# A two-layer graph network over a dense 8192 x 8192 matrix: the first tile taken in pieces behind products of zeros, the last row finished by chunks, and stores issued in front of a later row's powers

## The chip, the cores and the metric

The kernel runs on one core of a Trainium2 chip. The metric is the device time of one execution in microseconds (us). The engines are TensorE (PE, with its weight loads as PEld), VectorE (DVE), ScalarE (ACT), GpSimd (POOL) and SyncE (SP), which only issues transfers. Transfers that POOL issues have a queue of their own beside SP's.

## The reference

```
def layernorm(x): return (x - mean(x)) / sqrt(var(x) + 1e-5)       # over the 128 features

neigh = adj @ x                                                    # adj 8192 x 8192, x 8192 x 128, fp32
x = layernorm(x + x @ W_self.T + neigh @ W_neigh.T + b0)
A = adj + eye(8192)
dinv = where(A.sum(1) > 0, A.sum(1) ** -0.5, 0)
x = layernorm(x + relu(dinv[:, None] * A * dinv[None, :] @ (x @ W1.T + b1)))
```

## The kernel before

The matrix is cut into 16 x 16 tiles of 512 x 512 (`NB = 16`, `MB = 512`), each loaded as 128 partitions x 2048 fp32, 1 MB. Both layers multiply by it. `STEPS` lists 416 tile loads in order: kinds F and D serve layer 0 (D serves layer 1 as well, with the same load), L and X serve layer 1 alone. The last 64 steps, kind X, end the rows of layer 1: rows 0, 1 and 2 end close together (after their 8th, 10th and 12th tile), then one row every four tiles.

A product of fp32 quality is made of three fp32r products. ACT rounds the tile into `a_hi` (L221, `round_tile`), DVE subtracts for `a_lo` (L344, `rest_of_tile`), and PE multiplies `a_hi` by the low and the high part of the small operand (L586, `high`, eight products of 512 columns) and `a_lo` by the high part (L592, `low`, four). `raw` has room for four tiles (`RAW = 4`): SP waits for the `a_lo` of the tile four before and issues the next load (L192). The small operand of layer 0 is z = x @ (centred W_neigh), made block by block: SP loads a block of x (L184), `project_x` multiplies it (L579), `round_z` (ACT, L210) and `rest_of_z` (DVE, L305) split it. Before, three blocks are made ahead of the first tile, and one behind each tile of row 0 after that. The order on each engine is the order of the Python loops over `t`, in which a helper is called for the rows that ended so many steps ago.

The end of a row of layer 1 goes through these steps: `add_low` (DVE, L400) adds stored low parts to the sum, `project_row` (PE, L622) multiplies by W1, `relu` (ACT, L256, four chunks of 128), `residual` (DVE, L413) adds x1 into one of three buffers `h2`, `measure_last` (DVE, L350 bn_stats and L353 bn_aggr), `powers_last` (POOL, L522 to L529, with pow at L526), `finish` (ACT, L264, four chunks) and `store_y` (POOL, L534; the last row's by SP, L201). `residual(row)` waits until the store of row - 3, which used the same buffer, has landed. POOL calls `powers_last` for the row that ended four steps ago and then `store_y` for the row that ended eight steps ago:

```
                for row in ended1(t - 4):
                    powers_last(row)
                for row in ended1(t - 8):
                    if row < NB - 1:
                        store_y(row)
```

## Time and profile before

| | |
|---|---|
| median of 3 runs | 1489.99 us (1488.79, 1489.99, 1495.3) |
| the profiled execution | 1488.27 us |
| its span in the trace | 1486.5 us |
| PE busy | 98% of the span |
| DVE, ACT, POOL busy | 72%, 59%, 18% |
| from HBM | 452.99 MB read, 17.83 MB written, 317 GB/s over the span |

Times in the trace count from the start of the span. A row of a timeline gives the start, the duration, the engine, the line and the operation, output before input, and in brackets how long the engine had been idle and for whom it waited. In the name of a tile its buffer number is left out: `acc` is `acc0` or `acc1`, `h`, `x` and `low_own` are the three buffers of `h2` in the last part. Each PE product is recorded with its latency, so records of products that follow one another overlap: 512 columns are recorded as 0.39 us and follow at 0.23. A busy PE is therefore not yet a PE at its best pace.

### The profile page before, as it was taken

The numbers are of one execution on the slowest core, as the hardware profiler recorded it, in microseconds if no ns is written. First come the engines' busy times: TensorE is split into PE (matmuls) and PEld (weight loads), VectorE is DVE, ScalarE is ACT, GpSimd is POOL, SyncE is SP. The second block draws the span as 40 slices with busy tenths as digits, with TensorE's granted clock in tenths as the row PEclk, the third lists the DMA queues.
The fourth block names the chain that finished last, engine by engine and source line by source line (L and its number), as shares of the span: only waits on it lengthen the run. The fifth ranks groups of instructions, "written<-read, shape, count | busy, mean of one in ns | idle before, by whom it ended". The sixth has DMA issues, their size and how long they took to land.

```text
span 1486.5 us, 16469 instructions
## 1 busy us (share of the span) xinstructions
PE 1458.8 (98%) x6498; PEld 1196.4 (80%) x6498; DVE 1074.6 (72%) x906; ACT 879.9 (59%) x621; POOL 270.1 (18%) x269
## 2 busy tenths in 40 slices
PE   7999999999999999999999999999999999999996
PEld 6877778888888888888888888888888888777875
DVE  5888887778686758567585756756755755789997
ACT  5667665656565546455464544544544544677886
POOL 0013111202020202020020200200200231344554
PEclk9999999999999999999999999999999999999999
DMA  9999999889998978789797888887887899998995
GB/s 361 337 363 365 368 376 345 331 326 338 325 348 302 347 273 324 284 269 337 272 343 263 299 276 265 298 289 262 295 287 262 292 390 339 343 352 330 382 356 193
DMA packets 73629, 472.16 MB, mean 318 GB/s; under 512 B 8928, under 2 KB 9568, under 8 KB 20304
## 3 DMA queue, kind: packets, MB, share of 16 engines
q1 hardware_dynamic: 62880, 440.76, 80.4%
q0 software_dynamic: 10672, 30.35, 6.4%
q8 instruction: 51, 0.84, 0.2%
q14 instruction: 26, 0.21, 0.0%
HBM read 452.99 MB, written 17.83 MB: 317 GB/s over the span
## 4 chain that ended last, share of the span: by engine, by line
PE 85%; DVE 5%; DMA 5%; ACT 2%; issue 2%; POOL 0%; SPq 0%; ACTq 0%; DVEq 0%
PE acc L586 30%; PE acc L592 15%; PE own L586 13%; PE late L586 12%; PE own L592 7%; PE late L592 6%; DMA raw<-tiles 4%; DVE a_lo L344 4%; ACT a_hi L221 2%; PE acc L600 1%; PE late L622 1%; DVE stats L350 1%; DMA out<-h 1%; PE late L579 0%; DMA x<-x_t 0%
## 5 line engine op out<-in xcount | busy, mean ns | idle before, releaser
L344 DVE TENSOR_TENSOR a_lo<-raw,a_hi 128x2048 fp32r<-128x2048 f32 x416 | 950.0, 2289 | 381.3 <-ACT a_hi L221 378.4
L221 ACT ACTIVATE a_hi<-raw 128x2048 fp32r<-128x2048 f32 x416 | 797.8, 1918 | 578.0 <-PE own L586 245.2
L586 PE MATMUL acc<-a_hi,z_lo 128*128 128x512 f32 x1024 | 405.8, 396 | 2.6 <-ACT a_hi L221 2.6
L586 PE MATMUL acc<-a_hi,z_hi 128*128 128x512 f32 x1024 | 399.6, 390 | 0.0
L592 PE MATMUL acc<-a_lo,z_hi 128*128 128x512 f32 x1024 | 277.1, 392 | 1.4 <-DVE a_lo L344 1.2
L592 PEld LDWEIGHTS acc<-a_lo,z_hi 128*128 128x128 f32 x1024 | 191.2, 188 | 47.4 <-DVE a_lo L344 8.1
L586 PEld LDWEIGHTS acc<-a_hi,z_lo 128*128 128x128 f32 x1024 | 192.5, 188 | 45.4 <-issue 4.8
L586 PEld LDWEIGHTS acc<-a_hi,z_hi 128*128 128x128 f32 x1024 | 192.6, 188 | 41.1 <-issue 1.9
L586 PE MATMUL own<-a_hi,g_lo 128*128 128x512 f32 x464 | 181.0, 390 | 0.0
L586 PE MATMUL own<-a_hi,g_hi 128*128 128x512 f32 x464 | 180.6, 389 | 0.0
L586 PE MATMUL late<-a_hi,g_lo 128*128 128x512 f32 x384 | 152.8, 398 | 0.0
L586 PE MATMUL late<-a_hi,g_hi 128*128 128x512 f32 x384 | 149.5, 389 | 0.0
L592 PE MATMUL own<-a_lo,g_hi 128*128 128x512 f32 x464 | 125.3, 392 | 6.3 <-DVE a_lo L344 6.3
L592 PEld LDWEIGHTS own<-a_lo,g_hi 128*128 128x128 f32 x464 | 87.4, 189 | 25.5 <-DVE a_lo L344 7.5
L592 PE MATMUL late<-a_lo,g_hi 128*128 128x512 f32 x384 | 102.7, 389 | 0.0
L586 PEld LDWEIGHTS own<-a_hi,g_hi 128*128 128x128 f32 x464 | 87.1, 188 | 18.0
L586 PEld LDWEIGHTS own<-a_hi,g_lo 128*128 128x128 f32 x464 | 87.1, 188 | 18.0
L586 PEld LDWEIGHTS late<-a_hi,g_lo 128*128 128x128 f32 x384 | 72.1, 188 | 16.7 <-issue 1.9
L586 PEld LDWEIGHTS late<-a_hi,g_hi 128*128 128x128 f32 x384 | 72.1, 188 | 16.7 <-issue 1.9
L592 PEld LDWEIGHTS late<-a_lo,g_hi 128*128 128x128 f32 x384 | 72.1, 188 | 15.1
L499 POOL DMA_DIRECT2D low_spill<-raw x20 | 17.6, 879 | 359.1 <-DVE raw L388 359.1
L586 PE MATMUL acc<-a_hi,g_lo 128*128 128x512 f32 x176 | 69.9, 397 | 0.0
(104 smaller groups left out, 823.5 us busy)
## 6 DMA issues: line engine op xcount, KB each, us to landing
raw<-tiles SPq DMA_DIRECT2D x416, 1024.0 KB, 6.2
low_spill<-raw POOLq DMA_DIRECT2D x24, 256.0 KB, 6.1
wide<-x_t POOLq DMA_DIRECT2D x16, 256.0 KB, 6.4
x_spill<-x POOLq DMA_DIRECT2D x16, 256.0 KB, 6.3
z_lo<-low_spill POOLq DMA_DIRECT2D x16, 256.0 KB, 8.0
z_hi<-x_spill POOLq DMA_DIRECT2D x15, 256.0 KB, 6.3
low_spill<-low_own POOLq DMA_DIRECT2D x12, 256.0 KB, 5.9
out<-h POOLq DMA_DIRECT2D x5, 256.0 KB, 6.8
```

Of the source, the lines that this page charges most:

```text
L221: nc.scalar.activation(a_hi[:, t % 2, :, :], raw[:, n * TILE:(n + 1) * TILE].rearrange("p (c m) -> p c m", c=KC), ACT.Copy).then_inc(s_hi, 1)
L344: nc.vector.tensor_tensor(a_lo[:, t % 2, :, :], raw[:, n * TILE:(n + 1) * TILE].rearrange("p (c m) -> p c m", c=KC), a_hi[:, t % 2, :, :]. ...
L350: done = nc.vector.bn_stats(stats[:, c, :], from_h[:, c, :])
L499: pool.dma_start(low_spill[row, :, :], low_late, accum_op=ALU.add).then_inc(s_latest, 16)
L586: done = nc.tensor.matmul(bank[:, :], part[:, c, :], a_hi[:, t % 2, c, :], start=first and c == 0 and part is lo, stop=False)
L592: done = nc.tensor.matmul(bank[:, :], hi[:, c, :], a_lo[:, t % 2, c, :], start=False, stop=final and c == KC - 1)
L600: nc.tensor.matmul(acc[row % 2][:, :], ws_t[:, :], wide[:, :], start=False, stop=True).then_inc(s_row, 1)
L622: done = nc.tensor.matmul(ps_out[row % 2][:, c, :], sum_t[row % 2][:, c * P:(c + 1) * P], w1c[:, :], start=True, stop=True)
```

## The change

Six things are changed.

1. SP loads the first tile as four transfers of 256 KB, each with its own semaphore, and the blocks of x one by one in front of the tile of the same number.
2. ACT and DVE split the first tile in four pieces behind z block 0 alone; PE multiplies each piece when it is there (`first_tile`), and z blocks 1 and 2 are made behind the first tile's high and low products.
3. DVE fills a part of `g_hi` with zeros; PE multiplies it into `acc1` six times before block 0 of x and four times behind it (`keep_busy`).
4. POOL calls `store_y` ahead of `powers_last` in each step.
5. The last row is summed, multiplied, passed through relu and added by chunks of 128 columns, each with a semaphore; each chunk's product has a PSUM bank of its own (`last_row`, `project_last`, `relu_last`).
6. The last row's two small operations and the final scaling move from POOL and ACT to DVE (only the pow stays on POOL), and its store is issued in two halves.

```diff
             for t, (_, row, col) in enumerate(STEPS):
+                if 0 < t < NB:
+                    load_x(t)
                 if t >= RAW:
                     sp.wait_ge(s_lo, t - RAW + 1)
                 n = t % RAW
-                sp.dma_start(raw[:, n * TILE:(n + 1) * TILE], tiles[row * NB + col, :, :]).then_inc(s_raw[n], 16)
                 if t == 0:
-                    load_x(1)
-                    load_x(2)
-                elif t + 2 < NB:
-                    load_x(t + 2)
+                    for c in range(KC):
+                        sp.dma_start(raw[:, c * MB:(c + 1) * MB], tiles[0, :, c * MB:(c + 1) * MB]
+                                     ).then_inc(s_chunk[c], 16)
...
+            half = KC // 2
+            for c in (0, half):
+                sp.wait_ge(s_yhalf, c // half + 1)
+                sp.dma_start(out_v[NB - 1, :, c:c + half, :], h2[(NB - 1) % 3][:, c:c + half, :]).then_inc(s_ylast, 16)
...
+            def round_first():
+                for c in range(KC):
+                    act.wait_ge(s_chunk[c], 16)
+                    done = nc.scalar.activation(a_hi[:, 0, c, :], raw[:, c * MB:(c + 1) * MB], ACT.Copy)
+                    done.then_inc(s_hi0 if c < KC - 1 else s_hi, 1)
...
+            def relu_last():
+                act.wait_ge(s_res, NB - 1)
+                for c in range(KC):
+                    act.wait_ge(s_pjc, c + 1)
+                    k = (NB - 1) * KC + c
+                    nc.scalar.activation(relu_v[:, c, :], last_out[c][:, 0:F], ACT.Relu, scale=dinv[:, k:k + 1]
+                                         ).then_inc(s_reluc, 1)
...
+            nc.vector.memset(g_hi[:, NB - 1, :, :].bitcast(fp32), 0.0).then_inc(s_warm, 1)
             dve.wait_ge(s_wnld, 16)
...
+            def last_row():
+                row, n = NB - 1, (NB - 1) % 3
+                dve.wait_ge(s_lofree, END1[row] + 1)
+                dve.wait_ge(s_pj, row - 1)
+                for c in range(KC):
+                    at = slice(c * P, (c + 1) * P)
+                    nc.vector.tensor_tensor(sum_t[row % 2][:, at], last_sum[n][:, at], low_back[:, row, at], ALU.add
+                                            ).then_inc(s_sumc, 1)
+                dve.wait_ge(s_yst[n], 16 * (row // 3))
+                for c in range(KC):
+                    dve.wait_ge(s_reluc, c + 1)
+                    nc.vector.tensor_tensor(h2[n][:, c, :], relu_v[:, c, :], x1_back[:, row, c, :], ALU.add
+                                            ).then_inc(s_resc, 1)
+                    if c > 0:
+                        dve.wait_ge(s_resc, c)
+                        nc.vector.bn_stats(stats[:, c - 1, :], h2[n][:, c - 1, :])
+                dve.wait_ge(s_resc, KC)
+                step_done(nc.vector.bn_stats(stats[:, KC - 1, :], h2[n][:, KC - 1, :]), START + NB + row + 1)
+                for c in range(KC):
+                    done = nc.vector.bn_aggr(mean_var2[:, n, c, :], stats[:, c, :])
+                step_done(done, START + NB + row + 2)
+                dve.wait_ge(s_rstd2, row)
+                nc.vector.tensor_scalar(pow_in2[:, :], mean_var2[:, n, :, 1], EPS, None, ALU.add).then_inc(s_stat2, 1)
+                dve.wait_ge(s_rstd2, row + 1)
+                for c in range(KC):
+                    done = nc.vector.tensor_scalar(h2[n][:, c, :], h2[n][:, c, :], mean_var2[:, n, c, 0:1],
+                                                   rstd2[:, n, c:c + 1], ALU.subtract, ALU.mult)
+                    if c % 2 == 1:
+                        done.then_inc(s_yhalf, 1)
...
+            def power_of_last():
+                pool.wait_ge(s_stat2, NB)
+                nc.gpsimd.tensor_tensor(rstd2[:, (NB - 1) % 3, :], pow_in2[:, :], minus_half[:, 0:KC], ALU.pow
+                                        ).then_inc(s_rstd2, 1)
...
-                for row in ended1(t - 4):
-                    powers_last(row)
+                if t == COUNT + 3:
+                    power_of_last()
                 for row in ended1(t - 8):
                     if row < NB - 1:
                         store_y(row)
+                for row in ended1(t - 4):
+                    if row < NB - 1:
+                        powers_last(row)
...
+            def keep_busy(times):
+                zeros = g_hi[:, NB - 1, :, :]
+                for _ in range(times):
+                    nc.tensor.matmul(acc1[:, :], zeros[:, 0, :], zeros.rearrange("p c f -> p (c f)"),
+                                     start=True, stop=True)
...
+            def first_tile():
+                pe.wait_ge(s_z, 1)
+                for c in range(KC):
+                    if c < KC - 1:
+                        pe.wait_ge(s_hi0, c + 1)
+                    else:
+                        pe.wait_ge(s_hi, 1)
+                    for part in (z_lo, z_hi):
+                        done = nc.tensor.matmul(acc0[:, :], part[:, 0, c, :], a_hi[:, 0, c, :],
+                                                start=c == 0 and part is z_lo, stop=False)
+                done.then_inc(s_hifree, 1)
+                project_x(1)
+                pe.wait_ge(s_lo, 1)
+                low(acc0, 0, z_hi[:, 0, :, :], False).then_inc(s_lofree, 1)
...
-            for j in range(AHEAD):
-                project_x(j)
-            for t in range(COUNT + 2):
+            pe.wait_ge(s_warm, 1)
+            keep_busy(6)
+            pe.wait_ge(s_wn, 1)
+            project_x(0)
+            keep_busy(4)
+            first_tile()
+            project_x(2)
+            for t in range(1, COUNT + 2):
```

The change moves instructions at three places. The first is the start of PE's program. Before, three blocks of x (L579) stand ahead of the first tile:

```order
L579 MATMUL late<-wn_t,h 128x128 [waits x_staged0,wn_shifted]
L579 MATMUL late<-wn_t,h 128x128 x3
L579 MATMUL late<-wn_t,x 128x128 [waits x_staged1]
L579 MATMUL late<-wn_t,x 128x128 x3
L579 MATMUL ps_tr<-wn_t,low_own 128x128 [waits x_staged2]
L579 MATMUL ps_tr<-wn_t,low_own 128x128 x3
L586 MATMUL acc<-a_hi,z_lo 128x512 [waits a_hi_ready,z_ready]
```

In the changed kernel one block stands there, between products of zeros (L661, from `g_hi`), and the tile's products wait piece by piece:

```order
L661 MATMUL acc<-g_hi 128x512 [waits zeros_ready]
L661 MATMUL acc<-g_hi 128x512 x5
L669 MATMUL late<-wn_t,h 128x128 [waits x_staged0,wn_shifted]
L669 MATMUL late<-wn_t,h 128x128 x3
L661 MATMUL acc<-g_hi 128x512 x4
L724 MATMUL acc<-a_hi,z_lo 128x512 [waits first_tile_chunks_a_hi_ready,z_ready]
L724 MATMUL acc<-a_hi,z_hi 128x512
L724 MATMUL acc<-a_hi,z_lo 128x512 [waits first_tile_chunks_a_hi_ready]
```

Blocks 1 and 2 of x have moved behind the first tile's high and low products.

The second is POOL's program where rows 0 to 3 of the last part end. Each row's powers are four operations (before L522 to L529, in the change L600 to L607); `h`, `x`, `low_own` are the buffers of rows 0, 1 and 2. Before, behind the powers of row 1:

```order
L522 TENSOR_TENSOR pow_in<-mean_var,eps 128x4 [waits last_stats_ready]
L523 TENSOR_TENSOR shift<-mean_var,minus_one 128x4
L526 TENSOR_TENSOR rstd<-pow_in,minus_half 128x4 [waits pool_step]
L529 TENSOR_TENSOR shift<-shift,rstd 128x4 [waits pool_step]
L534 DMA out<-h 128x4x128 [waits y_ready]
L534 DMA out<-x 128x4x128 [waits y_ready]
```

In the changed kernel, at the same place:

```order
L617 DMA out<-h 128x4x128 [waits y_ready]
L600 TENSOR_TENSOR pow_in<-mean_var,eps 128x4 [waits last_stats_ready]
L601 TENSOR_TENSOR shift<-mean_var,minus_one 128x4
L604 TENSOR_TENSOR rstd<-pow_in,minus_half 128x4 [waits pool_step]
L607 TENSOR_TENSOR shift<-shift,rstd 128x4 [waits pool_step]
L617 DMA out<-x 128x4x128 [waits y_ready]
```

The store of row 0 has moved in front of the powers of row 2.

The third is the end of DVE's program, from the sum of the last row on. Before:

```order
L400 TENSOR_TENSOR wide<-acc,z_lo 128x512 [waits row_projected,last_low_back,a_lo_multiplied]
L413 TENSOR_TENSOR h<-raw,z_hi 128x512 [waits y_stored0,relu_ready]
L350 BN_STATS stats<-h 128x6 [waits residual_added]
L350 BN_STATS stats<-h 128x6 x3
L353 BN_AGGR mean_var<-stats 128x2 [waits dve_step]
L353 BN_AGGR mean_var<-stats 128x2 x3
```

In the changed kernel, from the first residual on:

```order
L472 TENSOR_TENSOR h<-raw,z_hi 128x128 [waits last_row_relu_chunk,y_stored0]
L472 TENSOR_TENSOR h<-raw,z_hi 128x128 [waits last_row_relu_chunk]
L476 BN_STATS stats<-h 128x6 [waits last_row_residual_chunk]
L472 TENSOR_TENSOR h<-raw,z_hi 128x128 [waits last_row_relu_chunk]
L476 BN_STATS stats<-h 128x6 [waits last_row_residual_chunk]
L472 TENSOR_TENSOR h<-raw,z_hi 128x128 [waits last_row_relu_chunk]
L476 BN_STATS stats<-h 128x6 [waits last_row_residual_chunk]
L478 BN_STATS stats<-h 128x6 [waits last_row_residual_chunk]
L480 BN_AGGR mean_var<-stats 128x2 [waits dve_step]
L480 BN_AGGR mean_var<-stats 128x2 x3
L483 TENSOR_SCALAR pow_in<-mean_var 128x4 [waits last_powers_ready,dve_step]
L486 TENSOR_SCALAR h<-h,mean_var,rstd 128x128 [waits last_powers_ready]
```

Sums, residuals and statistics are in quarters, and the scaling of the last row, which was ACT's, has come to DVE.

## Rows read from the trace of the kernel before

**Rows 1.** The page, part 1: busy us, share of the span, instructions.

```profile
PE 1458.8 (98%) x6498; PEld 1196.4 (80%) x6498; DVE 1074.6 (72%) x906; ACT 879.9 (59%) x621; POOL 270.1 (18%) x269
```

**Rows 2.** Timeline, 0 to 24: start us, us, engine, operation, [idle before].

```profile
4.18 2.05 PE L579 MATMUL late<-wn_t,h 128*128 128x128 f32 x8 [4.18 <-DMA h<-x_t]
...
6.89 0.69 DVE L305 TENSOR_TENSOR z_lo<-late,z_hi 128x508 fp32r<-128x508 f32 x1 [3.74 <-ACT z_hi L210]
...
7.81 2.07 PE L579 MATMUL late<-wn_t,x 128*128 128x128 f32 x8 [1.58 <-DMA x<-x_t]
...
14.16 0.47 PE L586 MATMUL acc<-a_hi,z_lo 128*128 128x512 f32 x1 [2.57 <-ACT a_hi L221]
...
18.58 1.05 PE L579 MATMUL own<-wn_t,raw 128*128 128x128 f32 x8
...
19.39 0.47 PE L586 MATMUL acc<-a_hi,z_lo 128*128 128x512 f32 x1
...
23.04 0.48 PE L586 MATMUL acc<-a_hi,z_lo 128*128 128x512 f32 x1
```

**Rows 3.** Windows: busy us by engine, granted clock, DMA share, GB/s.

```profile
8.00:12.00 4.00, 3.59 (x16) 3.29 (x16) 0.69 (x1) 0.97 (x2) 0.10 (x1) 1.00 1.02 426
...
16.00:20.00 4.00, 4.00 (x18) 3.31 (x18) 3.35 (x3) 2.25 (x2) 0.00 (x0) 0.69 0.86 288
...
60.00:80.00 20.00, 20.00 (x94) 16.31 (x93) 16.60 (x22) 13.29 (x10) 1.23 (x3) 1.00 0.86 322
...
180.00:200.00 20.00, 19.58 (x84) 15.27 (x83) 16.82 (x14) 12.62 (x8) 1.49 (x3) 1.00 0.97 370
...
1338.00:1342.00 4.00, 2.17 (x5) 1.78 (x6) 3.97 (x10) 1.91 (x1) 0.94 (x1) 0.68 0.28 84
```

**Rows 4.** Timelines, 1318 to 1340 and the end, one engine a row.

```profile
1318.73 1.63 ACT L264 ACTIVATE h<-h,shift,rstd 128x128 f32<-128x128 f32 x4
...
1323.36 0.20 POOL L529 TENSOR_TENSOR shift<-shift,rstd 128x4 f32<-128x4 f32 x1
...
1328.91 2.29 DVE L344 TENSOR_TENSOR a_lo<-raw,a_hi 128x2048 fp32r<-128x2048 f32 x1 [0.32 <-ACT a_hi L221]
...
1331.67 1.63 ACT L264 ACTIVATE low_own<-low_own,shift,rstd 128x128 f32<-128x128 f32 x4
...
1336.89 0.69 DVE L413 TENSOR_TENSOR h<-raw,z_hi 128x512 f32<-128x512 f32 x1 [5.68 <-DMA out<-h]
...
1339.83 2.08 PE L592 MATMUL own<-a_lo,g_hi 128*128 128x512 f32 x4 [4.63 <-DVE a_lo L344]
...
1482.76 0.40 SPq L201 DMA_DIRECT2D out<-h  x1
```

**Rows 5.** The chain that ended last: start us, us, what.

```profile
1328.59 8.20 DMA out<-h
...
1474.10 0.70 DVE wide L400
...
1476.04 1.15 ACT raw L256 x4
...
1477.95 0.88 DVE stats L350 x4
...
1479.74 1.04 POOL rstd L526
```

**Rows 6.** Waits, 100 to 216: us in total, times, longest us.

```profile
ACT a_hi L221 <- DMA raw<-tiles: 30.1, 29, 2.2
```

**Rows 7.** Line 192 (tile loads), issued 62 to 85.

```profile
DMA to landing us min/median/max: 4.8/4.9/6.0
```

**Rows 8.** DMA issues, 1470 to the end: KB each, us to landing.

```profile
out<-low_own POOLq DMA_DIRECT2D x1, 256.0 KB, 2.8
...
out<-h SPq DMA_DIRECT2D x1, 256.0 KB, 2.3
```

**Rows 9.** Lines by form, VectorE: xcount | busy us, mean ns.

```profile
L380 DVE TENSOR_SCALAR x<-h,mean_var,pow_out 128x128 f32<-128x128 f32 x64 | 17.8, 342 | 0.0
```

More of the change, by code:

```diff
@@ L21 @@
 STAGED = 4
-AHEAD = 3
 LAST = F - 1
@@ L68, in two_layers, with loads @@
     out_v = out.rearrange("(i c p) f -> i p c f", c=KC, p=P)
+    def loads(t):
+        return t // RAW + (t % RAW > 0)
     def ended0(t):
@@ L147, in two_layers @@
         last_sum = [acc0, own, acc1]
+        last_out = [late1, ps_tr, own, acc1]
         ps_out = [chunked(t[:, :]) for t in late]
         tr_v = chunked(ps_tr[:, :])
+        s_warm = sem("zeros_ready")
+        s_chunk = [sem(f"first_tile_chunk{c}_loaded") for c in range(KC)]
+        s_hi0 = sem("first_tile_chunks_a_hi_ready")
         s_wnld, s_wn = sem("wn_loaded"), sem("wn_shifted")
@@ L266, in finish @@
                 done.then_inc(s_y, 1)
-            for j in range(AHEAD):
-                round_z(j)
-            for t in range(COUNT + 9):
+            round_z(0)
+            round_first()
+            round_z(1)
+            for t in range(1, COUNT + 9):
                 if t < COUNT:
                     round_tile(t)
-                if 2 <= t and t + 1 < NB:
+                if t + 1 < NB:
                     round_z(t + 1)
@@ L281, in _ @@
                 for row in ended1(t - 3):
-                    relu(row)
+                    if row < NB - 1:
+                        relu(row)
+                    else:
+                        relu_last()
                 for row in scaled(t - 1):
@@ L285, in _ @@
                 for row in ended1(t - 8):
-                    finish(row)
+                    if row < NB - 1:
+                        finish(row)
         @block.vector
@@ L417, in measure_last @@
                 statistics(h2[row % 3], mean_var2[:, row % 3, :, :], START + NB + row + 1, s_stat2)
[L419 to L421 removed]
+            def last_row():
[27 more added lines that the diff above has]
+                        done.then_inc(s_yhalf, 1)
+            rest_of_z(0)
+            rest_of_first()
+            rest_of_z(1)
+            for t in range(1, COUNT + 5):
                 if t < COUNT:
@@ L425, in _ @@
                     add_one(t + 2)
-                if 2 <= t and t + 1 < NB:
+                if t + 1 < NB:
                     rest_of_z(t + 1)
@@ L434, in _ @@
                 for row in ended1(t - 1):
-                    add_low(row)
+                    if row < NB - 1:
+                        add_low(row)
                 for n in grouped(t - 2):
@@ L440, in _ @@
                 for row in ended1(t - 3):
-                    residual(row)
+                    if row < NB - 1:
+                        residual(row)
                 for row in ended1(t - 4):
-                    measure_last(row)
+                    if row < NB - 1:
+                        measure_last(row)
                 for row in scaled(t):
@@ L624, in project_row, with project_last @@
                 done.then_inc(s_pj, 1)
+            def first_tile():
+                pe.wait_ge(s_z, 1)
+                for c in range(KC):
+                    if c < KC - 1:
+                        pe.wait_ge(s_hi0, c + 1)
+                    else:
+                        pe.wait_ge(s_hi, 1)
[6 more added lines that the diff above has]
+                low(acc0, 0, z_hi[:, 0, :, :], False).then_inc(s_lofree, 1)
+            def project_last():
+                pe.wait_ge(s_relu, NB - 2)
+                pe.wait_ge(s_acc, NB - 1)
+                for c in range(KC):
+                    pe.wait_ge(s_sumc, c + 1)
+                    nc.tensor.matmul(last_out[c][:, 0:F], sum_t[(NB - 1) % 2][:, c * P:(c + 1) * P], w1c[:, :],
+                                     start=True, stop=True).then_inc(s_pjc, 1)
             def layer0_tile(t, row, col, double):
-                if t in (0, END0[row - 1] + 1, END0[row - 1] + 2) and row >= 2:
+                if t in (END0[row - 1] + 1, END0[row - 1] + 2) and row >= 2:
                     pe.wait_ge(s_oa, row - 1)
@@ L634, in layer0_tile @@
                 opens = STEPS[t - 1][1] != row and STEPS[t][2] == SB * (row // SB)
-                done = high(acc[row % 2], t, *z, opens or t == 0)
+                done = high(acc[row % 2], t, *z, opens)
                 if double:
@@ L697, in _ @@
                 for row in ended1(t - 1):
-                    project_row(row)
+                    if row < NB - 1:
+                        project_row(row)
+                    else:
+                        project_last()
 def kernel(x, adj, L0_gnn_W, L0_gnn_b, L1_gnn_W, L1_gnn_b):
```

32 lines of the change are left out of this document (19 added, 13 removed).

## The prediction

> **What bounds the kernel now.** I read the page first: TensorE is busy for 98% of the span [rows 1], so only places where it waits, or where its products are slow, can give much. There are three kinds. The first is the start: the timeline of TensorE shows the first product of a tile at 14.16 us, the first of tile 1 at 19.39 [rows 2]. From tile 1 on a tile of row 0 takes 3.63 (19.39 to 23.04 is 3.65). In the windows the granted clock is 0.69 between 16 and 20 us [rows 3]: part of the first tile ran at 1.2 GHz, after TensorE had been idle for 2.57 us ahead of 14.16. The four x products at 7.81 took 2.07 and those at 18.58 took 1.05 [rows 2], so they ran at 1.2 GHz too, whatever the record of the clock (1.00) says there. The second is a single stop late in the kernel: in the timeline of VectorE the residual of row 3 of the last part stood 5.68 us for a store, and TensorE stood 4.63 us for the VectorE work behind it [rows 4], and the clock was 0.68 in that window [rows 3]. The third is the chain behind the last tile: TensorE's last product of it ends at 1474.08, where the chain goes over to VectorE's sum [rows 5], and the span at 1486.5.
>
> Between start and stop there is one more limit that the change does not touch. From 100 to 216 us ScalarE waited 29 times, 30.1 us in total, for tiles from HBM [rows 6]; the DMA share in such a stretch is 0.97, in 60 to 80 it is 0.86 [rows 3]. There the loads set the pace. This decides whether an earlier start lasts.
>
> **Start.** Loads of x block 0 and of tile 0 keep their places in SP's queue, in front of x block 1, so x 0 is multiplied from 4.18 and x 1 can be from 7.81, as now. Six products of zeros stand ahead: VectorE's memset of 512 columns I put at 0.6, since a subtraction of 508 takes 0.69 [rows 2]; six products of 512 columns at 1.2 GHz are 6 x 0.43 = 2.6 us, and 3.1 at most (four slow ones took 2.08 [rows 4]). They end near 4.0, before x 0 is there, so they cost nothing; if they end 0.3 late, that is the price. The x products end at 6.23, z_lo begins at 6.89 and ends at 7.6 [rows 2]; the 0.6 between is ScalarE's z_hi. Four more zero products end between 7.2 and 8.0. ScalarE now rounds the first tile right behind z_hi 0, in four pieces: the whole took 1.9, a start more for each piece makes 2.1, the last is ready at 6.85 + 2.1 = 8.9. Each piece needs two products of 0.23, so the eight end at about 9.4 at 2.4 GHz, 11.4 if all of them are at 1.2. Then come x 1 (1.05, to 10.4), z_hi 1 (0.6, to 11.0), tile 1's rounding (1.9, to 12.9) and its first products at 13.0. Tile 1 must have landed: it stands right behind x 1 in the new queue, 1.05 MB at 426 GB/s [rows 3] is 2.5 us, 7.8 + 2.5 = 10.3, in time. VectorE's rest of tile 1 (2.29 [rows 4]) ends at 15.2, four low products 0.9, x 3 0.9, so tile 2 begins at 17.0 where it began at 23.04. **Start: 6.0 earlier**.
>
> Does it last? In row 0 a tile with its x block is 1.31 MB every 3.63 us, 361 GB/s; the queue has given 426 [rows 3], which is 3.1 us, so the loads gain 0.5 us a tile on the products, and over row 0 they are again as far ahead as four buffers allow. In 60 to 80 us, where the DMA share is 0.86 [rows 3], there are 2.8 us idle, which an earlier TensorE can use. In the stretch from 100 to 216 the pace is the loads' own, but its beginning moves with the buffers freed before it. What can be lost is the lead that the stream had built up: a tile landed 4.9 us after its issue in 62 to 85 us [rows 7], which leaves ScalarE 10.9 (four tiles of 2.72) - 4.9 - 1.9 - 2.3, some 1.8 us, in hand. I take 0.5 of these as lost, and as the bound all of them with the start itself 1.7 short. Start: 5.5, from 2.5 to 6.5.
>
> **The stop at row 3.** GpSimd's queue held the store of row 0 behind the powers of row 2, which waited for statistics of row 2. ScalarE had finished row 0 at 1320.36, and the powers of row 1 ended at 1323.56 [rows 4]; the store was issued at 1328.59 and landed 8.20 later, at 1336.79 [rows 5]. Now it is issued at 1323.6, 5.0 us earlier, and lands at 1331.8. VectorE's tile ahead of the residual ends at 1331.20 [rows 4], so the wait shrinks from 5.68 to 0.6. Residual (0.6) and rest of tile (2.3) then end at 1334.7, and TensorE, which had stopped at 1335.2 (1339.83 less 4.63), finds it ready: the stop of 4.6 goes. With it goes the slow clock behind it: the four low products at 1339.83 took 2.08 [rows 4] where four take 1.07 at 2.4 GHz, and the next two or three are slow too: 1.4 together. What is late next: the tile behind (2.29) comes after row 3's statistics (1.2) and is ready 0.3 after TensorE wants it. The powers of row 2 start 0.8 later (one store's issue), and their user, ScalarE's finish of row 2, began at 1331.67 [rows 4], 3.1 us after them. 4.6 + 1.4 - 0.3 = 5.7. The other moved stores wait for ScalarE's finish of their row, which ends ahead of the statistics that the powers behind them need, so they hold nothing up. Against the gain: until the stop the loads were the limit here too, and the stop filled all four buffers; without it a tile may be late. A group of four tiles and a store is 4.5 MB every 11.8 us, 380 GB/s, between what the queue gave in the limited stretch (370) and 426 [rows 3]. I take 0.4 off. **Stop: 5.3**, from 2.5 to 6.3.
>
> **End**, counted from E = 1474.08. Now: sum 0.70, four products (to E + 1.94), four relus 1.15, then a residual, statistics 0.88 (to E + 4.75), aggregates and two small operations, GpSimd's pow to E + 6.70 [rows 5], a small product and ScalarE's finish (1.65), SP's store at E + 8.68 [rows 4], landed 2.3 later [rows 8]. By pieces of 128 columns: first sum 0.28 (64 operations of this width took 17.8 [rows 9]), its product and its relu about 0.4 each (a quarter of 1.2 and of 1.15, and the latency of one), so the first residual starts at E + 1.1. The four relus end at E + 1.9 (0.74 + 1.15). VectorE then has four residuals and four bn_stats, eight at about 0.2 (0.88 for four stats) with waits between, so it ends at E + 2.9, not E + 4.75. Aggregates 0.4, one tensor_scalar instead of GpSimd's two small operations with their hand-over 0.2, the pow 1.04: E + 4.65, not E + 6.70. Then four tensor_scalars on VectorE at 0.28 instead of ScalarE's 1.65: E + 5.85. The second half's store takes the place of the whole one: **2.8 earlier**, from 2.0 to 3.3 (each hand-over 0.05 dearer, or half a store landing 0.4 sooner).
>
> Row 14's store, on GpSimd, comes right behind that pow and beside these four tensor_scalars. The same store landed 2.8 after its issue before [rows 8]; issued at E + 4.65 it is there at E + 7.5, against E + 8.15 for the last half: hidden. The Trainium skill (SBUF — State Buffer, the box on the "DVE blocks DMA" trap) states that GpSimd can't write descriptors while VectorE runs a two-port operation. By that rule it would be held 1.1 us, land at E + 8.6 and take 0.5 from the gain. No row here shows VectorE holding back an issue of GpSimd's, and the sum goes without it.
>
> **Sum.** 5.5 + 5.3 + 2.8 = 13.6. The profiled execution took 1488.27, so 1474.7; it is 1.7 below the median of the three runs and 0.5 below the fastest, so a median of the changed kernel lies at 1475.2 to 1476.4; I take **1475.5**.
>
> **The rivals.**
> (a) The loads take the start's gain: the limited stretch begins sooner and ends where it did but for 1 or 2 us. For it: 29 waits in 116 us. Against: the idle time of 60 to 80. Start 1.5, total 9.6: 1479.5.
> (b) Zero products don't raise the clock. Then the first tile's eight end at 11.4, x 1 at 13.4, its low ones at 15.1, x 2 at 17.1, and tile 1 begins there, 2.3 earlier than now. Total 10.4: 1478.7. For it: no row shows a product of zeros. Against: whatever was multiplied, the clock was up at 18.58, behind products that had followed one another since 14.16, and not at 7.81, behind a gap [rows 2]. The Trainium skill (TensorE: Matmul & The Clock Gate, Part 1) ties the rise to how busy the array has been, not to its data; that page would make this rival small.
> (c) Loads take the stop's place: tiles behind 1335 come late by 3 in total. Stop 2.5, total 10.8: 1478.3.
> (d) Slower: a store ahead of powers holds GpSimd until ScalarE's finish of its row, the powers come late, ScalarE's next finish waits with the tile's rounding behind it. It decides where powers end over 3.1 us later than now, the hand that row 2's had; 5 us late, 1.9 in each of 12 rows is 23, less 8.3 for start and end: 1504. Against it: ScalarE's finish of row 0 was done 3.2 us before the powers of row 1 [rows 4].
> (e) The change doesn't do what it says at row 3: the store is issued sooner and lands no sooner, queued behind loads. Its 8.20 already holds such a queue. Total 8.3: 1481.
>
> **Chances.** Forecast 0.55 (its own range 1473 to 1478); (a) 0.12, (b) 0.08, (c) 0.12, two of them together (about 1482 to 1484) 0.06, (e) 0.04, (d) 0.03. Range 1470 to 1482.5: it takes in single rivals (a), (b), (c) and (e), and below it both bounds of start and stop. What a measurement can tell from no change is about 0.5%, 7.4 us: faster 0.92, the same 0.05, slower 0.03.
>
> **What would show it.** In the new profile: first product of tile 1 at 13 and of tile 2 at 17; granted clock full from about 8 us on, no half after 12; the residual of row 3 waiting below 1.5 us, TensorE not stopping there; from the last low product to the end of the span 9.6 us, not 12.4. Waits of ScalarE for tiles between 90 and 210 us in total over 36 us would speak for (a), more than 12 us behind the stop for (c). I would be wrong by much if GpSimd's queue waits for ScalarE in each row, or if row 0's tiles are late from the second on.

## The result, and the profile after

The changed kernel took 1484.1 us (median of 7 runs, 1480.96 to 1486.94), the kernel before 1494.8 beside it (7 runs, 1488.79 to 1496.88): ratio 0.994, 95% interval 0.9919 to 0.9961. A second comparison gave 1481.63 (7) against 1491.06 (15), 0.9936, 0.9913 to 0.9959. By these ratios the gain is 9.0 and 9.5 us, and both intervals end below the 13.6 that were forecast (12.1 and 13.0). The forecast time was 1475.5, with 1482.5 as the upper end: the first median lies above it, the second inside. The trace below is of the changed kernel's longest run, 1486.94 us with a span of 1485.1, so stretches are read here and not whole spans.

The page, part 1, of the changed kernel (to [rows 1]):

```profile
PE 1463.1 (99%) x6508; PEld 1194.8 (80%) x6508; DVE 1076.3 (72%) x921; ACT 879.0 (59%) x620; POOL 270.2 (18%) x266
```

Timelines of the changed kernel: the start (to [rows 2]), the place of the stop and the end (to [rows 4]).

```profile
1.46 2.93 PE L661 MATMUL acc<-g_hi 128*128 128x512 f32 x6 [1.46 <-DVE g_hi L325]
...
4.30 1.73 PE L669 MATMUL late<-wn_t,h 128*128 128x128 f32 x8
5.78 1.16 PE L661 MATMUL acc<-g_hi 128*128 128x512 f32 x4
7.43 0.50 PE L724 MATMUL acc<-a_hi,z_lo 128*128 128x512 f32 x1 [0.48 <-DVE z_lo L337]
...
9.11 0.63 ACT L240 ACTIVATE a_hi<-raw 128x512 fp32r<-128x512 f32 x1 [0.57 <-DMA raw<-tiles]
...
10.36 1.05 PE L669 MATMUL late<-wn_t,x 128*128 128x128 f32 x8
...
12.40 1.91 ACT L233 ACTIVATE a_hi<-raw 128x2048 fp32r<-128x2048 f32 x1 [0.35 <-DMA raw<-tiles]
...
14.45 0.47 PE L676 MATMUL acc<-a_hi,z_lo 128*128 128x512 f32 x1 [0.23 <-ACT a_hi L233]
...
17.74 1.05 PE L669 MATMUL own<-wn_t,raw 128*128 128x128 f32 x8
18.55 0.47 PE L676 MATMUL acc<-a_hi,z_lo 128*128 128x512 f32 x1
...
1324.18 0.81 POOL L617 DMA_DIRECT2D out<-h  x1
...
1331.31 0.68 DVE L455 TENSOR_TENSOR h<-raw,z_hi 128x512 f32<-128x512 f32 x1
...
1335.67 0.62 PE L682 MATMUL own<-a_lo,g_hi 128*128 128x512 f32 x2
...
1474.68 0.88 DVE L467 TENSOR_TENSOR wide<-acc,z_lo 128x128 f32<-128x128 f32 x4
1476.43 0.49 DVE L472 TENSOR_TENSOR h<-raw,z_hi 128x128 f32<-128x128 f32 x2 [0.87 <-ACT raw L283]
...
1478.56 0.17 DVE L483 TENSOR_SCALAR pow_in<-mean_var 128x4 f32<-128x4 f32 x1
1479.85 1.11 DVE L486 TENSOR_SCALAR h<-h,mean_var,rstd 128x128 f32<-128x128 f32 x4 [1.12 <-POOL rstd L612]
...
1480.61 0.95 SPq L213 DMA_DIRECT2D out<-h  x2
```

Tile 1 begins at 14.45 and tile 2 at 18.55, 4.9 and 4.5 earlier than in [rows 2], where 13 and 17 were forecast: the last piece of tile 0 was late (0.57) and so was tile 1 (landed at 12.4, forecast 10.3). The store of row 0 is issued at 1324.18; the residual of row 3 at 1331.31 and the products behind it (the window of this view ends behind two of the four) have no wait. From the last sum (1474.68) to the end of the span it is 10.4 us, not 12.4; forecast was 9.6.

Windows of the changed kernel (to [rows 3]) show a full clock at both places, and the first a queue that is slow while it loads the four pieces:

```profile
4.00:8.00 4.00, 3.52 (x15) 2.55 (x15) 1.31 (x3) 1.84 (x4) 0.00 (x0) 1.00 0.82 233
8.00:12.00 4.00, 3.54 (x19) 2.45 (x18) 1.96 (x3) 1.72 (x3) 0.00 (x0) 1.00 1.03 412
...
16.00:20.00 4.00, 3.84 (x21) 2.98 (x20) 3.73 (x4) 2.63 (x3) 1.38 (x3) 1.00 1.03 408
...
1338.00:1342.00 4.00, 4.00 (x23) 3.46 (x22) 4.00 (x4) 2.96 (x6) 2.79 (x4) 1.00 1.01 418
```

Windows of the kernel before, for the first of these:

```profile
4.00:8.00 4.00, 2.24 (x9) 1.98 (x10) 0.69 (x1) 0.59 (x1) 0.00 (x0) 1.00 1.02 393
```

Waits of the changed kernel, 100 to 216 (to [rows 6]) and then ScalarE's from 1340 to 1450, where the kernel before has no wait for a tile:

```profile
ACT a_hi L233 <- DMA raw<-tiles: 21.6, 21, 2.3
...
ACT a_hi L233 <- DMA raw<-tiles: 6.7, 9, 1.1
```

DMA issues of the changed kernel, 62 to 85: 7.5 us from issue to landing, where [rows 7] have 4.9.

```profile
raw<-tiles SPq DMA_DIRECT2D x8, 1024.0 KB, 7.5
```

### The profile page after: what moved, and what is told of

It reads as the page before. It is cut to its first block, busy times and chain, and to the rows that moved or that the text cites. A ratio compares the mean times of both kernels' runs of the same rounds, so it can differ in the third digit from the quotient of the medians.

```text
span 1485.1 us, 16505 instructions
## 1 busy us (share of the span) xinstructions
PE 1463.1 (99%) x6508; PEld 1194.8 (80%) x6508; DVE 1076.3 (72%) x921; ACT 879.0 (59%) x620; POOL 270.2 (18%) x266
## 4 chain that ended last, share of the span: by engine, by line
PE 79%; DMA 8%; DVE 7%; ACT 3%; issue 2%; SPq 0%; POOL 0%; DVEq 0%; ACTq 0%
PE acc L676 27%; PE acc L682 14%; PE own L676 13%; PE late L676 12%; DMA raw<-tiles 8%; PE own L682 7%; PE late L682 6%; DVE a_lo L376 5%; ACT a_hi L233 3%; PE acc L690 1%; DVE stats L392 1%; PE late L712 0%; PE ps_tr L698 0%; PE late L669 0%; DVE mean_var L395 0%
## 5 line engine op out<-in xcount | busy, mean ns | idle before, releaser
L682 PEld LDWEIGHTS own<-a_lo,g_hi 128*128 128x128 f32 x464 | 86.8, 188 | 21.8 <-DVE a_lo L376 3.8
L676 PEld LDWEIGHTS own<-a_hi,g_lo 128*128 128x128 f32 x464 | 87.5, 189 | 18.6 <-issue 0.5
```

Source lines behind the costliest of these rows:

```text
L676: done = nc.tensor.matmul(bank[:, :], part[:, c, :], a_hi[:, t % 2, c, :], start=first and c == 0 and part is lo, stop=False)
L682: done = nc.tensor.matmul(bank[:, :], hi[:, c, :], a_lo[:, t % 2, c, :], start=False, stop=final and c == KC - 1)
```

## The experiments

Medians stand beside the kernel before on the same chip; "whole" means all tiles loaded in full. Two marks are read in each trace: VectorE's `deg_pos` at the end of a row of layer 0, and its sum (`add_low`) at the end of a row of the last layer.

**Each third of the change alone.** `e_pool` is the kernel before with this order, `e_start` has items 1 to 3 of the change, `e_end` items 5 and 6:

```
+                for row in ended1(t - 8):
+                    if row < NB - 1:
+                        store_y(row)
                 for row in ended1(t - 4):
-                    powers_last(row)
+                    if row < NB - 1:
+                        powers_last(row)
-                for row in ended1(t - 8):
-                    if row < NB - 1:
-                        store_y(row)
```

> The kernel before with one part of the change alone: GpSimd's stores ahead of the powers (item 4; the last row's powers stay first). Theory L (loads give the gain back): the residual of row 3 waits under 1.5 us, the sums of rows 4 to 8 come 5 to 6 us earlier than in the kernel before, then ScalarE and VectorE wait for tiles, and by row 15 less than 2.5 us of it is left; the median gains 0 to 3 us. Theory F (the forecast's sizes): 5.3 us gained and still there at row 15.

> The kernel before with items 1 to 3 alone (first tile in pieces behind products of zeros, blocks of x one by one). Theory L: tile 2 begins 4 to 5 us earlier than before, and the statistics of rows 1 and 2 of layer 0 come less than 1.5 us earlier, since the loads set the pace there; 0 to 2.5 us gained in the median. Theory F: 5.5 us gained.

> The kernel before with items 5 and 6 alone (last row by chunks). Nothing loads any more at that point, so both theories say the same: from the end of the last tile's products to the end of the span 9.6 us instead of 12.4, and 2.5 to 3 us gained in the median.

| | median (runs) | before | ratio, 95% interval | gain |
|---|---|---|---|---|
| e_pool | 1485.73 (12) | 1490.74 (29) | 0.9976, 0.9963 to 0.999 | 3.6 |
| e_start | 1487.65 (12) | 1490.74 | 0.9975, 0.9958 to 0.9991 | 3.7 |
| e_end | 1487.95 (12) | 1490.74 | 0.9987, 0.9971 to 1.0002 | 1.9 |

The gain is (1 - ratio) x 1490.74. The three add up to 9.2, what the whole change gives, so no large loss between the parts is needed to explain it. One by one the medians settle little: the intervals allow 1.5 to 5.5, 1.3 to 6.3 and up to 4.3 us, which takes in each forecast term (5.3, 5.5, 2.8), and the plain differences of the medians are 5.0, 3.1 and 2.8. The sizes are therefore read from the traces below. In the trace of e_end it is 10.2 us from the last sum to the end of the span, not the 9.6 expected.

**The first tile in one transfer (`e_whole`), and the changed kernel again (`after2`).**

```
-                    for c in range(KC):
-                        sp.dma_start(raw[:, c * MB:(c + 1) * MB], tiles[0, :, c * MB:(c + 1) * MB]
-                                     ).then_inc(s_chunk[c], 16)
+                    sp.dma_start(raw[:, 0:TILE], tiles[0, :, :]).then_inc(s_chunk[0], 16)
```

> The changed kernel with the first tile loaded by one transfer again; ScalarE, VectorE and TensorE still take it in four pieces. Theory P (the four transfers of 256 KB themselves slowed the queue, which moved 233 GB/s from 4 to 8 us where the kernel before moved 393): the stretch from 4 to 8 us moves over 350 GB/s, block 2 of x is multiplied near 11 us instead of 13.1, tile 2 begins near 17.0 instead of 18.6. In the median up to 2 us better than the changed kernel (theory L says that the loads are the limit behind it, so an earlier stream lasts). Rival (the slow stretch was chance or the order of the blocks): block 2 near 13 us again and no difference.

> The changed kernel once more, beside the three that follow. Both theories: 0.5 to 0.7% faster than the kernel before; again 210 to 260 GB/s from 4 to 8 us, and the lead over the kernel before smaller at row 3 of layer 0 than at tile 2 of row 0, and smaller at row 15 of the last part than at row 8.

Windows of e_whole:

```profile
4.00:8.00 4.00, 3.39 (x12) 2.84 (x12) 0.30 (x1) 0.92 (x2) 0.00 (x0) 1.00 1.02 412
```

The queue keeps 412 GB/s with one transfer (418 in the trace of `e_best` below, which has the same edit), so the 233 come from the pieces (e_start has 233 too). But in this trace tile 1 begins at 15.2 and tile 2 at 19.3, 0.7 later than with pieces, against the 17.0 expected. The slow part is TensorE's pace and not the queue: block 0 of x is multiplied at 5.00, TensorE had paused 0.61 behind the zeros, and its products then ran at the pace of 1.2 GHz until 10.75. (In both traces with one transfer block 0 is later, 4.63 and 5.00 against 4.19 to 4.30 with pieces and zeros.) Timeline of TensorE in e_whole, then in e_best, where the pause was 0.24 and the pace full:

```profile
5.00 2.05 PE L668 MATMUL late<-wn_t,h 128*128 128x128 f32 x8 [0.61 <-DMA h<-x_t]
```

```profile
13.56 0.47 PE L675 MATMUL acc<-a_hi,z_lo 128*128 128x512 f32 x1 [0.76 <-ACT a_hi L231]
...
17.65 0.47 PE L675 MATMUL acc<-a_hi,z_lo 128*128 128x512 f32 x1
```

With the full pace one transfer has tile 2 at 17.65, where seven traces with pieces and zeros have 17.8 to 18.6. The median is the same all the same: 1482.05 (6), ratio 0.9944, 0.9924 to 0.9963, against 0.9936 of after2. What is gained at tile 2 does not reach the end of row 0: see the leads below.

**Without the zero products (`e_nozeros`).**

```
-            keep_busy(6)
...
-            keep_busy(4)
```

> The changed kernel without its ten products of zeros, the rest as it is. By the forecast's terms: x 0 is multiplied at 1.2 GHz as it is with them (1.73 us for four against 2.07), the first tile's eight products behind a pause take 0.4 each at the lower clock, where they take 0.23 to 0.24 with zeros ahead, but they also wait for their pieces to land, which hides part. Tile 1 at 15.0 to 16.3 instead of 14.4, tile 2 at 19 to 20.4 instead of 18.6; granted clock 0.5 to 0.7 in 8 to 12 us. If the clock's rise came from somewhere else than the zeros, tile 1 stays at 14.4 with a full clock from 8 us. Median 0.5 to 1.5 above the changed kernel's, which a measurement here hardly tells from nothing; the trace decides.

Timeline of TensorE in e_nozeros:

```profile
4.11 2.05 PE L669 MATMUL late<-wn_t,h 128*128 128x128 f32 x8 [4.11 <-DMA h<-x_t]
...
8.15 0.63 PE L724 MATMUL acc<-a_hi,z_hi 128*128 128x512 f32 x1
8.58 0.63 PE L724 MATMUL acc<-a_hi,z_lo 128*128 128x512 f32 x1
9.01 0.63 PE L724 MATMUL acc<-a_hi,z_hi 128*128 128x512 f32 x1
...
15.02 0.47 PE L676 MATMUL acc<-a_hi,z_lo 128*128 128x512 f32 x1 [0.62 <-ACT a_hi L233]
```

The first tile's products follow one another at 0.43, the pace of 1.2 GHz (though the window's granted clock reads 1.00), where the changed kernel's have 0.24 to 0.35 and then wait for the last piece. So the zeros do raise the clock: in eight of the nine traces with zeros the first tile's products run at the full pace, and the ninth is e_whole with its pause. But they bring tile 1 forward by 0.6 only, 0.5 to 1.3 against the seven traces with pieces and zeros (13.75 to 14.55): at the faster pace TensorE waits for the loads. The window of e_nozeros over these products:

```profile
8.00:12.00 4.00, 4.00 (x14) 3.11 (x14) 2.05 (x4) 1.26 (x2) 0.00 (x0) 1.00 1.03 417
```

The median, 1483.73 (5), ratio 0.9939, 0.9925 to 0.9953, isn't told from the changed kernel's.

**Order of VectorE (`e_diag`).** `add_one` for a diagonal tile waits for the tile's load and ran two tiles ahead; it is put one tile ahead and in front of the rest of the tile.

```
+                if t + 1 in DIAGONAL:
+                    add_one(t + 1)
                 if t < COUNT:
                     rest_of_tile(t)
-                if t + 2 in DIAGONAL:
-                    add_one(t + 2)
```

> The changed kernel with VectorE's addition of one on the diagonal (which waits for the tile's load) made one step later, ahead of the rest of tile t for tile t + 1, instead of behind it for tile t + 2. Theory D (rows 12 to 15 lose the stop's gain because that addition wants its tile while it is still in flight, and holds VectorE's whole queue): VectorE's waits for tiles at the addition fall from 5.6 us in the last part to under 2, and the sums of rows 12 to 15 come 2 to 4 us sooner after that of row 11 than in the changed kernel; the median gains 1.5 to 4 us on it. Rival (the loads' rate alone is the limit): the wait moves to ScalarE's rounding and nothing is gained.

1481.6 (8), ratio 0.9935, 0.991 to 0.996: no difference. The edit took little away: VectorE's waits for tiles at this addition from 1300 on are 2.8 us, where `after` has 5.6 and `after2` 3.4, and under 2 was expected. So the run doesn't show that these waits set the time, and what is left of them isn't ruled out.

**Half the load.** All these load only the first half of the columns of some tiles and split and multiply old numbers in the other half; the sums are thus other numbers, the work on the engines is the same. `h_before`, `h_after`: tiles of rows 1 to 3 of layer 0 and the last 44 tiles. `h0_after`: row 0 as well. `hl_before`, `hl_after`: the last 44 tiles alone. `h_before2` and `before2` are second traces.

```
+    def half_load(t):
+        return NB <= t < 4 * NB or t >= COUNT - 64 + 20
...
+                    width = TILE // 2 if half_load(t) else TILE
-                    sp.dma_start(raw[:, n * TILE:(n + 1) * TILE], tiles[row * NB + col, :, :]).then_inc(s_raw[n], 16)
+                    sp.dma_start(raw[:, n * TILE:n * TILE + width], tiles[row * NB + col, :, 0:width]).then_inc(s_raw[n], 16)
```

> The kernel before with half of each tile (1024 of 2048 columns) left unloaded in rows 1 to 3 of layer 0 and in the last part from its 21st tile on; the products are made with what stands in the buffers. The load queue is then no limit in these two stretches. ScalarE's waits for tiles from 100 to 216 us fall from 30 to under 3 us, and the span shortens by 5 to 8 us.

> The changed kernel with the same halves left unloaded. Theory L (the forecast's sizes for start and stop were right where the loads are no limit, and the load queue gave them back): its median is 11 to 14 us below that of the kernel before with half loads, where the two full kernels are 9 apart or less. Theory F' (start and stop were simply sized too large): 9 us or less apart here too.

> The changed kernel with only the first half of the columns loaded for the tiles of rows 0 to 3 (from tile 4 on) and of the last 44 tiles of the last row; the other halves keep what an earlier tile left there, and row 0 is new against the run before that left half out. In the trace with full loads in row 0 the lead of TensorE over the kernel before went from 4.4 us at tile 2 to 3.8 at tile 12, 3.0 at tile 15 and 2.4 at tile 16; with halves from row 1 on it went 4.6, 3.3, 2.4, 1.8. Theory L (the loads of row 0 behind the slow first pieces take part of the lead): with half loads in row 0 no wait is left between tiles 2 and 12, the lead at tile 12 is 4.4 to 4.6, at tile 16 3.0 to 3.4. Theory X (most of the lead at tile 2 is no lead: the kernel before had multiplied x 4 ahead of tile 2, the changed one only x 3, so one x product of 0.83 is repaid at tile 13 or 14, and VectorE's z_lo of the last x block, which now stands behind tile 14 and no longer behind tile 12, costs 0.5 at tile 16): the two steps after tile 12 stay, 0.8 and 0.5 to 0.6, with or without the loads. Median 1471.5 to 1472.5 if both hold (1 us less than with full loads in row 0).

> The kernel before with the same half loads from row 1 to row 3 and in the last row (other halves keep old numbers): a second trace of a kernel already run, because its one trace had a span 13.4 us longer than the changed kernel's with the same halves while the medians lay only 8.7 apart. If the stop at row 3 of the last part is worth 4.6 and the half clock behind it varies from run to run, this trace has row 0 to row 4 of the last part 40.5 to 43.4 long (43.4 in the first trace, 37.8 in the changed kernel), and a span of 1478 to 1480. If the stop always has the half clock, it is 43 again and the difference of the medians comes from another place.

> The kernel before once more, for a second trace: is what the forecast read off one trace the usual size? Forecast's reading: residual of row 3 of the last part waits 5.68, TensorE stops 4.63, four low products behind it take 2.08 at the lower clock, row 0 to row 4 of the last part 43.3 long (sum to sum), row 4 to row 14 120.4. In the runs with the two other thirds of the change alone that keep this stop, row 0 to 4 took 43.5 and 41.7. If it varies: 41 to 43.5, so that stop and slow clock together are 4 to 5.7 with 4.8 as a middle; the length from row 4 to row 14 should be 119.5 to 122, as in the other kernels that keep the stop.

> The changed kernel with only the first half of the columns loaded for the last 44 tiles (20 of the last row's 64 are whole; the other halves keep what an earlier tile left). Theory L (without the stop the loads set the pace of the last row for a part of it): the stretch from row 4's to row 14's sum is 118.7 as in the two kernels with halves in more places, not 120.6 to 125.4, ScalarE doesn't wait for tiles there, and the median is 2 to 4 us below the changed kernel's, 1478 to 1480 beside a kernel before of 1491. Rival S (the loss in rows 4 to 14 is chance or the clock): median within 1 us of the changed kernel's 1481.6 to 1483.

> The kernel before with the same halves in the last 44 tiles alone. Theory L: the stop gave the loads time to catch up, so halving them here gains only what they cost around the stop: 0 to 2 us, median 1489 to 1491.5; the distance to the changed kernel with the same halves is then start 3.2 to 3.7, stop 4.7 and more, end 2.0, 10 to 12 us. Rival S: the distance is 9.5, as with full loads. The wait of the residual of row 3 should be 2.9 to 6.0.

| | median (runs) | ratio to the kernel before |
|---|---|---|
| h_before, h_before2 | 1481.38 (7), 1479.44 (4) | 0.993, 0.9915 |
| h_after, h0_after | 1472.7 (6), 1471.71 (4) | 0.9871, 0.9864 |
| hl_before, hl_after | 1486.8 (12), 1478.29 (6) | 0.9981, 0.9927 |
| before2 | 1492.57 (11) | 0.9999 |

With the same halves the two kernels are 8.7 and 8.5 us apart (6.7 from h_before2 to h_after), no more than with full loads. The larger distances expected, because loads were to eat the gain of the changed kernel alone, did not come: less load helps both. The kernel before gained more from it than expected, 9.7 and 12.0 where 5 to 8 were put down (hl_before 3.9, not 0 to 2). Why is in the stretches of the last layer, sum of row 0 to row 4 (the stop lies in it), and row 4 to row 14, in us:

| | traces | row 0 to 4 | row 4 to 14 |
|---|---|---|---|
| stop, whole | before, before2, e_start, e_end | 43.3, 44.6, 43.4, 41.7 | 120.5, 121.2, 123.3, 120.8 |
| no stop, whole | after, after2, e_pool, e_whole, e_diag, e_nozeros, e_best | 38.4, 38.3, 38.8, 37.7, 37.6, 38.3, 38.2 | 125.4, 121.8, 122.6, 121.1, 120.6, 123.5, 120.7 |
| stop, half | h_before, h_before2, hl_before | 43.4, 40.7, 41.2 | 120.6, 118.5, 119.7 |
| no stop, half | h_after, h0_after, hl_after | 37.8, 38.9, 38.1 | 118.7, 118.7, 118.7 |

By the means the stop is worth 43.25 - 38.2 = 5.1 with full loads, of which rows 4 to 14 take back 122.25 - 121.45 = 0.8; 4.3 stays. With halves it is worth 41.8 - 38.3 = 3.5, with 0.9 more later: 4.4. These are means of 3 to 7 traces that spread by up to 5 us, so the differences below 1 are not told from nothing. The stop itself shrinks with the load: it is a wait for a store, and the chain of waits has that store at 8.20, 7.27, 7.99 and 6.58 us from issue to landing in before, before2, e_start and e_end, at 5.92, 5.00 and 6.08 in h_before, h_before2 and hl_before. The landing is not all of it. The wait is the landing less the time by which the store was issued before VectorE came to the residual, and that was 2.2 to 2.7 us in five of these traces and nothing in before2 and h_before. There the last small operation of GpSimd ahead of the store took 3.69 us, not 1.49. In all seven it ended within 0.1 of the end of one of VectorE's `a_lo` operations beside it, in these two of the second in a row, in the others of the first. The chain of waits of before2:

```profile
1329.95 3.62 POOL shift L529
1333.57 7.27 DMA out<-h
```

Waits of h_before2, 1318 to 1340:

```profile
DVE h L417 <- DMA out<-h: 2.9, 1, 2.9
```

and of before2, 1318 to 1345:

```profile
DVE h L413 <- DMA out<-h: 7.4, 1, 7.4
```

What is behind it in h_before2 and before2 (timeline of TensorE, one row each; [rows 4] have 4.63 and 2.08):

```profile
1331.73 1.20 PE L596 MATMUL own<-a_lo,g_hi 128*128 128x512 f32 x4 [1.42 <-DVE a_lo L348]
```

```profile
1343.89 2.07 PE L592 MATMUL own<-a_lo,g_hi 128*128 128x512 f32 x4 [5.87 <-DVE a_lo L344]
```

Behind a pause of 1.42 TensorE went on at full pace, behind 4.4 to 5.9 at half at once. Pauses between have it too, only later: behind 3.00 in e_end, and 2.46 in hl_before, four products took 1.20 and 1.21 and then seven to eight followed one another at 0.43. Timeline of TensorE in e_end:

```profile
1338.70 1.20 PE L678 MATMUL own<-a_lo,g_hi 128*128 128x512 f32 x4 [3.00 <-DVE a_lo L373]
...
1340.10 0.63 PE L672 MATMUL acc<-a_hi,g_hi 128*128 128x512 f32 x1
1340.53 0.63 PE L672 MATMUL acc<-a_hi,g_lo 128*128 128x512 f32 x1
```

So six of the seven stops had a slow stretch behind them, of some 7 to 12 products.

That the last row's loads set its pace behind the stop in part: with halves rows 4 to 14 take 118.7 in the kernels without the stop, with full loads 122.2 in the mean. And in e_pool ScalarE waits for tiles 18 times there (waits of ScalarE, 1340 to 1450), in hl_after not at all.

```profile
ACT a_hi L231 <- DMA raw<-tiles: 12.7, 18, 1.3
```

The start, by h0_after. Timeline of TensorE, its first products of tiles 12 and 16, after those of the kernel before, whose row at 22.23 is the x product ahead of tile 2:

```profile
22.23 1.05 PE L579 MATMUL late<-wn_t,h 128*128 128x128 f32 x8
...
59.31 0.48 PE L586 MATMUL acc<-a_hi,z_lo 128*128 128x512 f32 x1
...
71.65 0.80 PE L586 MATMUL acc<-a_hi,z_lo 128*128 128x512 f32 x1
```

```profile
54.65 0.48 PE L680 MATMUL acc<-a_hi,z_lo 128*128 128x512 f32 x1
...
68.45 0.80 PE L680 MATMUL acc<-a_hi,z_lo 128*128 128x512 f32 x1
```

Lead over the kernel before at tiles 2, 12, 15 and 16: after 4.5, 3.8, 2.9, 2.4; h_after 4.9, 3.6, 2.6, 2.1; h0_after 4.7, 4.7, 3.8, 3.2. Between tiles 2 and 12 row 0's loads take 0.7 and 1.3 in the first two (0.2 to 0.5 in after2, e_start and hl_after), and with halves nothing is lost there. In e_best, with one transfer, the lead is 5.4, 3.7, 2.8, 2.2: the 0.9 more at tile 2 is gone at tile 12. Whatever the lead at tile 2, it is 2.1 to 3.3 at tile 16 in all ten traces with the new start. The steps behind tile 12 stay without the loads: 0.9 and 0.6. At tile 2 the kernel before has five x products behind it (the row at 22.23 is the fifth), the changed one four (17.74); it makes up for this one near the end of row 0. With it the last block's `z_lo` comes 1.5 ahead of tile 15's first product, before 2.8, and TensorE then waits for tile 15's `a_lo`; that they cause this second step is read from the order in the trace, and no run tests it.

**Both edits together (`e_best`):** first tile in one transfer, `add_one` early.

> The changed kernel with the first tile in one transfer and VectorE's add_one of the next diagonal tile ahead of the rest of the tile. Each edit alone was not told from the changed kernel by its median (1482.05 and 1481.6), each had a shorter span in its trace (1476.3 and 1478.5 or so). If the gains in the traces were real and add, 1478 to 1480; if they were the spread of single runs, 1481 to 1483. I expect the second.

1481.5 (6), ratio 0.9946, 0.9925 to 0.9968: as expected no better than the changed kernel. Its trace is its fastest run (1476.88), and so is that of e_whole (1478.06), which shows how far single traces mislead here.

## Why the prediction was wrong

The direction and the three places held. By the traces all three terms were too large (start 3.5, stop 4.3, end 2.0, together 9.8, beside 9.0 and 9.5 by the ratios), and the forecast gave two losses together only 6 in 100. For the start and the end this is clear of the spread between traces; for the stop it isn't.

**Start, forecast 6.0 and kept 5.5; measured 3.7, in traces 2.9 at the end of row 0 of layer 0 (75.4 in the mean of after, after2, e_start, e_diag and hl_after, 78.3 in before, before2, e_pool, e_end and hl_before) and 3.5 at the end of its row 15 (means 1277.3 and 1280.8). This step failed.** Three parts of it:
- "1.05 MB at 426 GB/s is 2.5 us, 7.8 + 2.5 = 10.3, in time". The pieces ahead of tile 1 moved at 233 GB/s, tile 1 landed at 12.4, and the last piece of tile 0 came 0.57 late: tile 2 at 18.55, not 17.0; 1.5 less. A faster queue alone would not have kept this: one transfer gave 0.9 of it back at tile 2 in e_best, and nothing of it was left at tile 16. The Trainium skill (DMA: Bandwidth & Descriptors, Bandwidth) advises transfers of at least 1 MiB; this trace agrees for the pieces of 256 KB, with 233 against 393 to 412. Whether their size or their rows of 2 KB made them slow isn't told apart here.
- "x 3 0.9, so tile 2 begins at 17.0 where it began at 23.04" compared two places with unequal work behind them: one x product more in the kernel before, 0.8 to 0.9, and VectorE's hand-over at the end of row 0, 0.6.
- Of the loads the forecast said that they would be again as far ahead as four buffers allow. Instead ScalarE waited 6.0 us in 9 waits before 100, and TensorE's lead fell by 0.7. Behind row 0 the lead then lasts: the same two groups of traces are 2.9 apart at the end of row 0 and 3.4 at the end of row 3, 215.6 against 219.0.

**Stop at row 3, forecast 5.3; measured 3.6 by e_pool (1.5 to 5.5), 4.3 by the means of the traces.** The wait went to nothing (forecast: below 1.5), TensorE runs through at full clock. Size: 5.1 where 5.7 was read off one trace; the stop varies with the store's landing and with its issue. Rows 4 to 14 take back 0.8 in the mean of the traces and up to 4 in one, where 0.4 was put down. That is rival (c) in a small measure: 12.7 us of waits for tiles are over its mark of 12 in e_pool, 6.7 are not in the changed kernel.

**End, forecast 2.8; measured 1.9, in traces 2.0.** The last sum begins at 1474.68, and the times are counted from it. The first residual comes 1.75 behind it, not 1.1: the first relu begins at 1475.97, 0.85 behind the start of its product, where the whole took 1.19 (1474.85 to 1476.04), so a hand-over by chunks costs nearly as much as one of the whole. The pow ends 5.1 behind the sum, not 4.65 (the forecast's own terms, 2.9 + 0.4 + 0.2 + 1.04, make 4.54), and VectorE's scaling 6.3, not 5.85. And from the end of the last issue (1480.61 + 0.95) to the end of the span it is 3.5, where the one store before had 3.3 (1482.76 + 0.40 to 1486.5).

**The rivals.** (a) is not what happened in 100 to 216: there are 21.6 us of waits, fewer than in [rows 6], and the lead lasts. Between 90 and 210, where its mark is 36, it is 21.8, and 16.3 to 31.5 in the other traces with the new start and full loads. The loss was in row 0. Its total, 9.6, is what was measured, but by another way. (b) fell by e_nozeros: zeros raise the clock. (d): no wait of VectorE or ScalarE for late powers; POOL waited for ScalarE's finish of a row in 11 of its stores (4.3 before the one at 1334.32, 7.8 at most), and nobody waited for POOL by it. (e): the store landed in time. POOL's store of row 14 took 0.79 beside the last operations of VectorE, as elsewhere, so that row doesn't show the hold-up that the Trainium skill (SBUF — State Buffer, the box on the "DVE blocks DMA" trap) describes.

**The absolute time.** 1475.5 was also made from a kernel before at 1490; its medians in these comparisons are 1490.7 to 1494.8, its single runs 1483.3 to 1500.3. With 9.2 off 1490 the forecast would have been 1480.8. So whether the median came out above 1482.5 hung in part on chance: those of after, after2, e_whole, e_diag and e_best are 1481.5 to 1484.1.

**Open:** why rows 1 to 3, paced by the loads, take 136.0 to 141.9 us with the same work and full loads; why the lead of e_best is lost within row 0; and how much of the stop's term was mis-sized, since its spread covers 5.3.

## What to carry to other kernels

Count the lead at a point where both kernels have the same work behind them; a start that comes earlier because a product is put off is partly a debt. A stop read off one trace is one sample of something that varies, here with one store's landing among loads (6.6 to 8.2 us) and with when it is issued (waits of 4.5 to 7.4); before it is priced, look at what the loads do when it is gone. Three terms that each look safe can all come out a fifth to a third too large: let the range hold that case.

## What was not expected of the hardware

Four transfers of 256 KB, each with rows of 2 KB out of rows of 8 KB, moved 233 GB/s at a DMA share of 0.82, the same megabyte in one transfer 412 at 1.02. And the granted clock in a window of 4 us read 1.00 while products of 512 columns followed one another at 0.43 us: the pace of the products is the safer sign. A small operation of GpSimd that takes 0.20 us at other places took 1.49 or 3.69 beside VectorE's `a_lo` operations, and ended with one of them.
